# Edge layers of a graph network: edge-vector dot before the product, outer product for vector messages, new step orders, no filler matmuls

**Profile.** How to read it: one execution, slowest core, us unless ns; L and a number is a source line. 1 busy time by engine, 2 the same in 40 slices (tenths; PEclk the granted TensorE clock), 3 DMA queues, 4 the chain that set the end, 5 groups by cost and what they waited for, 6 DMA issues and landing times. The chain is left out here.

```text
span 9597.2 us, 237267 instructions
## 1 busy us (share of the span) xinstructions
PE 8263.7 (86%) x58323; PEld 7546.5 (79%) x58323; DVE 8046.9 (84%) x40247; ACT 4432.2 (46%) x16907; POOL 5281.6 (55%) x6608
## 2 busy tenths in 40 slices
PE   7999999999997999788886888857787877579998
PEld 7999999999996888667665777747777777468887
DVE  7999999999997888788886888858888888767776
ACT  5888888888884333233232333312222222122222
POOL 4666666666666777655554555544444444223433
PEclk9999999999998999899998999978888888789999
DMA  3444444444442333222222222211111111111111
GB/s 99 140 139 141 137 142 137 141 138 141 138 141 74 77 78 77 66 68 67 68 67 61 56 57 57 57 36 41 40 39 39 40 40 39 32 46 54 54 53 47
DMA packets 1015946, 758.99 MB, mean 79 GB/s; under 512 B 459288, under 2 KB 975596, under 8 KB 1015166
## 3 DMA queue, kind: packets, MB, share of 16 engines
q1 hardware_dynamic: 737918, 458.36, 18.0%
q0 software_dynamic: 164352, 162.20, 7.0%
q10 hardware_dynamic: 112896, 130.11, 3.8%
HBM read 362.07 MB, written 393.72 MB: 79 GB/s over the span
## 5 line engine op out<-in xcount | busy, mean ns | idle before, releaser
L131 PE MATMUL bank<-ident 128*128 128x128 f32 x10000 | 1471.1, 296 | 97.2 <-PEq L895 59.3
L131 PEld LDWEIGHTS bank<-ident 128*128 128x128 f32 x10000 | 1408.6, 212 | 147.4 <-issue 59.8
L748 ACT ACTIVATE nodes_x<-nodes_z 128x161 f32<-128x161 f32 x2352 | 983.6, 422 | 283.4 <-DVE nodes_z L672 281.0
L1215 POOL DMA_INDIRECT table<-edge_new,edge_into_now x600 | 734.7, 1225 | 560.9 <-issue 510.6
L826 PE MATMUL bank<-self_v,nodes_v_t 128*128 128x98 f32 x4704 | 979.1, 290 | 0.0
L1183 POOL DMA_INDIRECT edge_rows<-table,edge_ends_now x416 | 523.2, 1258 | 598.7 <-DVE edge_carry L1068 532.9
L824 PE MATMUL bank<-self_s,nodes_s_t 128*128 128x65 f32 x4704 | 838.0, 260 | 3.8 <-ACT nodes_v_t L738 3.5
L672 DVE SCALAR_TENSOR_TENSOR nodes_z<-bank,nodes_z 128x162 f32<-128x162 f32 x2352 | 795.2, 379 | 48.0 <-PE bank L826 36.9
L824 PEld LDWEIGHTS bank<-self_s,nodes_s_t 128*128 128x128 f32 x4704 | 746.9, 192 | 39.1 <-issue 10.0
L1449 ACT ACTIVATE edge_sums<-bank 125x163 f32<-125x163 f32 x600 | 151.2, 304 | 1282.3 <-PE bank L1537 1282.3
L826 PEld LDWEIGHTS bank<-self_v,nodes_v_t 128*128 128x128 f32 x4704 | 718.7, 193 | 0.0
(11 more groups left out here) (496 smaller groups left out, 29524.1 us busy)
## 6 DMA issues: line engine op xcount, KB each, us to landing
table<-nodes_z SPq DMA_DIRECT2D x784, 164.0 KB, 1.8
nodes_z<-rows SPq DMA_DIRECT2D x392, 164.0 KB, 2.7
table<-nodes_z ACTq DMA_DIRECT2D x392, 164.0 KB, 2.8
out<-nodes_res ACTq DMA_DIRECT2D x392, 160.0 KB, 1.8
nodes_v_t<-x_t SPq DMA_DIRECT2D x392, 96.0 KB, 2.1
edge_dst_row<-dst SPq DMA_DIRECT2D x300, 122.1 KB
ordered<-edge_new SPq DMA_DIRECT2D x200, 160.2 KB
edge_rows<-ordered SPq DMA_DIRECT2D x200, 160.2 KB
```

What stands on the lines that cost most here:

```text
L131: pe.matmul(banks[2 * ((n + lead) % LANES) + odd][:, 0:128], w["ident"][:, :], w["ident"][:, :], start=True, stop=True)
L748: ins = act.activation(x3[:, k, :], z[:, l + 1, k, 0:X], ACT.Square, bias=z[:, l + 1, k, MEAN:MEAN + 1], scale=-1.0, accum_out=total[:, l, ...
L1215: p.indirect_dma_start(target, bass.IndirectOffsetOnAxis(ap=e["into_now"][:, k:k + 1], axis=0), e["new"][:, n, j, :], None, bounds_check=n ...
```

**Starting point.**

| | before |
|---|---|
| median of 3 runs | 9604.85 us (9598.58 to 9606.73) |
| the profiled execution | 9598.94 us, its span 9597.2 us |
| mean granted TensorE clock | 0.948 |
| TensorE busy | 8263.7 us (86%), 58,323 instructions |
| VectorE busy | 8046.9 us (84%), 40,247 instructions |
| ScalarE busy | 4432.2 us (46%), 16,907 instructions |
| GpSimd busy | 5281.6 us (55%), 6,608 instructions |
| first and last gather of the edge layers (L1183) | 2975.3 us in layer 0, 6340.7 us in layer 2 |

**Computes.**

```python
h = act(edge_scalars @ Wfc1);  w = h @ Wfc2                       # 192 weights per edge
w0, w1, w2, w3 = w[:, :64], w[:, 64:128], w[:, 128:160], w[:, 160:192]
e0, e1 = (xs @ Wl1_0 * a)[src], (einsum('num,uv->nvm', xv, Wl1_1) * a)[src]
sh0, sh1 = edge_attr_4[:, :1], edge_attr_4[:, 1:4]
mid0 = w0 * e0 * sh0                                              # 64 scalars
mid1 = w3 * einsum('eum,em->eu', e1, sh1) / sqrt(3)               # dot with the edge vector
mid2 = w1[:, :, None] * e0[:, :, None] * sh1[:, None, :]          # outer product
mid3 = w2[:, :, None] * e1 * sh0[:, :, None]
scal, vec = segment_sum([mid0, mid1], dst), segment_sum([mid2, mid3], dst)
out_s, out_v = scal @ Wl2_s * a, einsum('num,uv->nvm', vec, Wl2_v) * a
x = layernorm(x + self_connection(x) + alpha * concat(out_s, out_v))
```

**Patch.** The dot product with the edge vector is taken on the features (`along`: `fv_y = fv * ys`, with `ys` loaded from a new transposed copy of the edge vectors), by VectorE in layer 0 and by GpSimd in layers 1 and 2, so that `msg_d` shrinks from 195 to 65 columns. The vector messages of the scalars become one outer product (`outer`), and one instruction per tile adds the rest (`combine`). The matrices of the self connection are multiplied in the step `messages`, into columns of their own, instead of in `add_up`. `keep_attr` is split: `keep_into` waits for the scatter and store of the round before. Each layer has an order and a `part` of its own, and the fillers go.

```diff
-    part = 10.70
-    order = [("load", 0.0), ("keep_attr", 0.0), ("keep_busy0", 1.41), ("turn_attr", 2.9), ("roots", 3.95), ...
-             ("combine3", 24.85), ("add_up", 25.85), ... ("widen", 32.75), ("scatter", 33.1), ("store_new", 33.1)]
-    fill = [(3, 1, 6)]
+    part = (8.60, 8.60, 8.30)[l]
+    order = [
+             ...
+             [("keep_attr", 1.53), ("load", 1.92), ("load_dst", 3.29), ("roots", 4.7), ("root_attr", 5.13),
+              ("turn_attr", 5.93), ("mask", 7.03), ("copy_attr", 7.3), ("normalize", 7.63), ("hidden1", 8.33),
+              ("turn_src", 8.92), ("gather_next", 10.22), ("copy_src", 11.45), ("activate1", 11.68),
+              ("turn_dst", 11.77), ("keep_into", 13.22), ("copy_dst", 14.0), ("linear", 15.5),
+              ("copy_linear", 17.21), ("along", 17.63), ("weights", 17.87), ("products", 19.65), ("messages", 22.83),
+              ("outer", 25.15), ("add_self", 25.25), ("combine", 26.56), ("add_up", 27.26), ("copy_sums", 29.76),
+              ("limit_count", 30.16), ("invert", 32.19), ("part_attr", 33.01), ("half_factor", 33.79),
+              ("whole_factor", 33.95), ("add_messages", 35.77), ("measure", 38.12), ("merge", 38.73),
+              ("widen", 39.22), ("store_new", 40.2), ("scatter", 41.31)],
+             ...
+    along = "pool" if l else "dve"
...
+    def along_y(eng, n, i):
+        eng.wait_ge(t["act"][n], count_at(t, i + 1, "act", "linear_copied"))
...
+        eng.tensor_tensor(e["fv_y"][:, n, :], e["fv"][:, n, :], e["ys"][:, n, :], ALU.mult
+                          ).then_inc(t[along][n], 1)
...
+                sp.dma_start(e["ys"][:, n, :], y_t[:, bass.ds(i * ROWS + W * n, W)].unsqueeze(0).broadcast_to([U, 3, W])
+                             ).then_inc(attrs_loaded[n], 16)
...
-                one(v.tensor_tensor(e["p3"][:, n, :], b[0:V, W:2 * W], e["fv"][:, n, :], ALU.mult), n)
+                one(v.tensor_tensor(e["p3"][:, n, :], b[0:V, W:2 * W], e["fv_y"][:, n, :], ALU.mult), n)
-            def combine(k):
...
-                        if k == 0:
-                            v.tensor_scalar(scalars, bank[0:P, 0:1 + S], y, None, ALU.mult)
-                            ins = v.tensor_scalar(vectors, bank[0:P, 97:193], y, None, ALU.mult)
-                        else:
-                            o = 193 + (k - 1) * (1 + S)
-                            v.scalar_tensor_tensor(scalars, bank[0:P, o:o + 1 + S], y, scalars, ALU.mult, ALU.add)
-                            mv = vectors.rearrange("p (w c) -> p c w", c=3)[:, k - 1, :]
-                            ins = v.scalar_tensor_tensor(mv, bank[0:P, 1 + S:97], y, mv, ALU.mult, ALU.add)
+            def outer(n, i):
+                v.wait_ge(t["pe"][n], count_at(t, i + 1, "pe", "messages"))
+                own = slice(J * n, J * n + J)
+                v.tensor_tensor(e["msg"][:, n, :, 1 + VS:1 + X].rearrange("p j (w c) -> p j w c", c=3),
+                                pairs[n][0:P, :, 0:U].unsqueeze(3).broadcast_to([P, J, U, 3]),
+                                e["y"][:, own, 1:4].unsqueeze(2).broadcast_to([P, J, U, 3]), ALU.mult)
+                one(v.tensor_copy(e["msg"][:, n, :, 0:1 + S], pairs[n][0:P, :, U + 1 + X:U + 2 + X + S]), n)
+            def combine(n, i):
+                after(i, n, "outer")
+                for j in range(J):
+                    ins = v.scalar_tensor_tensor(e["msg"][:, n, j, 0:1 + X], banks[2 * n + j][0:P, U:U + 1 + X],
+                                                 e["y"][:, J * n + j, 0:1], e["msg"][:, n, j, 0:1 + X],
+                                                 ALU.mult, ALU.add)
+                one(ins, n)
...
-                    ins = pe.matmul(bank[0:P, 193:388], e["p3"][:, n, c], w["msg_d"][:, :], start=True, stop=True)
+                    pe.matmul(bank[0:P, U + 1 + X:U + 2 + X + S], e["p3"][:, n, c], w["msg_d"][:, :],
+                                    start=True, stop=True)
```

More of the change, by code:

```diff
@@ L890, in edge_weights @@
         r_wav = raw("wa_v", [V, 1], wa[S:S + U, :].unsqueeze(1).broadcast_to([U, 3, 1]))
-    w["msg_a"] = sb(f"edge{l}_msg_a", [128, 1 + S + U])
+    w["msg_a"] = sb(f"edge{l}_msg_a", [128, U + 1 + VS])
     w["msg_c"] = sb(f"edge{l}_msg_c", [V, V])
-    w["msg_d"] = sb(f"edge{l}_msg_d", [V, 3 * (1 + S)])
+    w["msg_d"] = sb(f"edge{l}_msg_d", [V, 1 + S])
     with nc.Block() as block:
@@ L918, in _ @@
                                 last_factor, None, ALU.mult)
-            v.tensor_scalar(w["msg_a"][0:S, 1:1 + S], r_ss[0:S, :], fan, None, ALU.mult)
-            v.tensor_scalar(w["msg_a"][S:128, 1 + S:1 + S + U], r_vs[S:128, :], fan, None, ALU.mult)
+            v.tensor_scalar(w["msg_a"][S:128, 0:U], r_vs[S:128, :], fan, None, ALU.mult)
+            v.tensor_scalar(w["msg_a"][0:S, U + 1:U + 1 + S], r_ss[0:S, :], fan, None, ALU.mult)
+            v.tensor_scalar(w["msg_d"][:, 1:1 + S], r_sv[:, :], fan * 3 ** -0.5, None, ALU.mult)
             if wa is not None:
-                v.tensor_scalar(w["msg_a"][0:S, 0:1], r_wa[:, :], fan, None, ALU.mult)
+                v.tensor_scalar(w["msg_a"][0:S, U:U + 1], r_wa[:, :], fan, None, ALU.mult)
+                v.tensor_scalar(w["msg_d"][:, 0:1], r_wav[:, :], fan * 3 ** -0.5, None, ALU.mult)
             for c in range(3):
[L924 to L930, removed]
+                v.tensor_scalar(w["msg_c"][:, :].rearrange("p (w c) -> p c w", c=3)[:, c, :], r_vv[:, :],
+                                w["mod3"][:, c:c + 1], fan, ALU.mult, ALU.mult)
     return basis, hid
@@ L1029, in edge_buffers @@
             ("y", [P, T, 4], F32),
+            ("ys", [V, LANES, W], F32),
+            ("fv_y", [V, LANES, W], F32),
+            ("attr_now", [P, LANES, J], F32),
             ("attrs", [P, T, 64], F32),
@@ L1080, in run_sums, with edges_layer @@
     return pe.matmul(banks[2 * n + 1][0:P, 0:m], e["carry"][:, n, P:W], before, start=False, stop=True)
-def edges_layer(nc, sem, sb, banks, inp, w, e, index, tables, ordered, l, nodes, edges):
+def edges_layer(nc, sem, sb, banks, pairs, inp, w, e, index, tables, ordered, l, nodes, edges):
     basis, hid = edge_weights(nc, sem, sb, inp, w, l)
@@ L1119, in edges_layer @@
-    order = [("load_dst", 0.0)] + [(step, begin + early) for step, begin in order]
-    fill = [(3, 1, 6)]
+    part = (8.60, 8.60, 8.30)[l]
+    order = [
+             [("keep_attr", 0.75), ("turn_attr", 1.84), ("load_dst", 4.12), ("load", 5.42), ("mask", 6.43),
+              ("copy_attr", 7.84), ("normalize", 8.49), ("hidden1", 10.17), ("turn_src", 10.83),
+              ("gather_next", 11.01), ("activate1", 11.38), ("copy_src", 13.46), ("hidden2", 13.69),
+              ("keep_into", 14.99), ("turn_dst", 15.05), ("activate2", 15.62), ("copy_dst", 17.58),
+              ("linear", 18.37), ("copy_linear", 18.84), ("along", 20.64), ("weights", 21.27), ("products", 21.57),
+              ("messages", 26.55), ("outer", 26.73), ("add_self", 26.74), ("combine", 28.19), ("add_up", 30.87),
+              ("copy_sums", 31.43), ("half_factor", 33.79), ("whole_factor", 34.66), ("add_messages", 35.25),
+              ("measure", 35.5), ("merge", 38.11), ("widen", 40.24), ("scatter", 41.16), ("store_new", 42.83)],
+             [("keep_attr", 1.53), ("load", 1.92), ("load_dst", 3.29), ("roots", 4.7), ("root_attr", 5.13),
[7 more added lines that the diff above has]
+              ("widen", 39.22), ("store_new", 40.2), ("scatter", 41.31)],
+             [("roots", 1.09), ("load", 1.22), ("keep_attr", 3.97), ("turn_attr", 4.78), ("root_attr", 5.31),
+              ("mask", 5.96), ("copy_attr", 6.63), ("hidden1", 7.38), ("normalize", 7.4), ("turn_src", 9.85),
+              ("copy_src", 10.47), ("load_dst", 11.44), ("gather_next", 12.28), ("turn_dst", 12.39),
+              ("keep_into", 12.79), ("copy_dst", 12.81), ("linear", 13.46), ("activate1", 16.12),
+              ("copy_linear", 17.83), ("along", 17.98), ("weights", 19.12), ("products", 20.12), ("messages", 23.9),
+              ("outer", 24.64), ("add_self", 27.84), ("combine", 28.01), ("add_up", 29.79), ("copy_sums", 30.77),
+              ("whole_factor", 32.06), ("add_messages", 32.57), ("measure", 33.65), ("merge", 36.32),
+              ("widen", 37.92), ("scatter", 40.72)]][l]
@@ new lines, in edges_layer @@
+    done = {"pe": {"turn_attr": "attr_turned", "turn_src": "src_turned", "hidden1": "hidden1", "turn_dst": "dst_turned",
+                   "hidden2": "hidden2", "linear": "linear", "weights": "weights", "messages": "messages",
+                   "add_up": "summed"},
+            "act": {"keep_attr": "attr_kept", "copy_attr": "attr_copied", "copy_src": "src_copied",
+                    "activate1": "activated1", "copy_dst": "dst_copied", "activate2": "activated2",
+                    "copy_linear": "linear_copied", "keep_into": "into_kept",
+                    "copy_sums": "sums_copied"},
+            "dve": {"root_attr": "root_attr", "normalize": "normed", "mask": "masked", "products": "products",
```

(105 more changed lines are left out.)

27 lines of the change are left out of this document (9 added, 18 removed).

**Effect.** The edit cost 8.9% of the run time.

The changed kernel takes 10,457.9 us, the median of four runs (10,449.6 to 10,468.6), against 9,601.7 us: 856 us more, a ratio of 1.089 with a 95% interval of 1.087 to 1.091. The profiled execution took 10,449.6 us, its span is 10,447.7 us.

The account below looks back on a forecast made before the run. The prediction took GpSimd as the bound in the three edge layers: steps of 9.3, 8.8 and 8.7 us make 2,680 us instead of about 3,250, a gain of 570, so 9,040 us, range 8,930 to 9,200.

Parts of the forecast that it names:

- so GpSimd binds: Edge layers: with VectorE at about 8 us and TensorE about 7.5 per step, GpSimd's 9.2 or 8.2 us sets the step.
- waits that the order leaves: Edge layers: allowance on top of GpSimd's sums, giving steps of 9.3, 8.8 and 8.7 us in layers 0, 1 and 2.
- such a circle out of the old kernel: Layers 1 and 2: VectorE's last operation, two scatters, next root; VectorE idles 1.57 us; moving the root ahead opens it.
- The floor of GpSimd: GpSimd's operations per step: six transfers, 9.2 us, in layer 0; four transfers, root and new multiplication, 8.2 us, in layers 1 and 2.
- VectorE's shorter combine: Edge layers: sixteen narrow instructions become one outer product, one copy and two wide ones, an estimated 2 us less per step.
- The way to slower: TensorE without fillers: clock falls to half, step about 14 us, time some 10,500 us; unlikely; chance of slower overall 0.04.

**Why the prediction was wrong.**

The forecast was 9,040 us (8,930 to 9,200), faster, with 4 chances in 100 for slower. The changed kernel takes 10,458 us, against 9,602 before.

**The main cause.** The new order of layer 2 puts the load of the destination rows behind the next lane's other loads in SyncE's list, and those wait for VectorE's combine. So each lane step ran once around a closed circle: GpSimd's root (the step that reads the destination rows), products, messages, combine (10.2 us), four loads (2.4 us), landing of the destination rows (5.0 us), next root: 17.6 us where the kernel before took 10.8. Moving this one load from 11.44 to 0.5 in the list, with nothing else changed, brought the kernel to 9,526 us, 931 us less and 0.8% less than the kernel before, and the step of layer 2 to 8.1 us.

**The step that failed.** The forecast said that VectorE then needs about 8 us and TensorE 7.5, "so GpSimd binds", and allowed 0.1 to 0.6 us per step for "waits that the order leaves". For layer 2 that made 8.7 us; the step took 17.9, with GpSimd idle 60% of the time. The forecast took the fullest engine for the bound. The kernel's engines work through fixed lists, and here a circle of waits through several lists set the step, far above each engine's sum. The forecast had just read such a circle out of the old kernel (scatter, root, VectorE) and checked that the new order opens it. It did not look for new ones, though the list had `load_dst` after its reader.

**Layers 0 and 1.** The same failure, smaller: 9.3 and 8.8 us were forecast, 11.7 and 12.1 us measured. SyncE's store of the new rows there waits for VectorE's last step and holds up the loads behind it. With layer 2's load moved and this store issued by GpSimd as well, the steps fell to 10.6 and 9.1 us and the kernel to 9,141.6 us, 4.8% faster than before. That this lies inside the range of the forecast says little for it: it is another kernel, two edits on.

**The floor of GpSimd held.** The forecast had 8.2 us for layer 2 by adding GpSimd's operations. With the circle opened the step is 8.13 us, and GpSimd is full. The closeness is in part luck: the new multiplication takes 0.73 us where 1 was assumed, and the four indirect transfers with their gaps 6.4 us where about 6.1 was. In layer 0, too, GpSimd sets the step once the store has moved: its six transfers take 9.4 us with their gaps (9.2 was forecast), and the store that it now issues takes the other 1.2 of the 10.6 us.

**The combine was off the path in the old kernel.** The forecast named VectorE's shorter combine, about 2 us per step, among what the change gains. The new arithmetic in the old order, fillers included, took 9,615 us against 9,598: no gain. In that order VectorE combines while GpSimd scatters and computes the root, and would wait for the root anyway; its wait grew from 1.66 to 2.82 us per lane step. In the step of layer 1 that was read, two other terms of the loop cancel: the new multiplication on GpSimd adds 0.7 us between the scatters and the root, and the addition of the self connection, moved behind VectorE's last operation on new rows, takes 0.6 us out. In layers 0 and 2 the loop was not read.

**The way to slower named the wrong cause, and its time was nearly right by luck.** It said that without the filler matmuls the clock falls and the time becomes some 10,500 us, and called that unlikely because TensorE would stay above the 80% busy share of layer 1. In the changed kernel TensorE was busy 80% of the stretch read in layer 1, and its granted clock there was 0.79 instead of 1.00. In layer 2 the mean was 0.69, between the levels of 1.2 and 2.4 GHz, but behind the waits: TensorE idled 5.04 us in the step read there before it began again, and its products of 250 columns took 1.0 us a pair against 0.58 at full clock in the kernel before. With the six fillers per lane step put back the kernel still took 10,404 us and the clock in layer 2 stayed at 0.70. With the load moved and no fillers the clock there was 0.98. The Trainium skill (TensorE: Matmul & The Clock Gate, What's actually happening) says that "the default state is throttled, and activity releases the throttle"; these runs agree, with 0.69 in layer 2 behind waits of 5 us and 0.98 once they were gone. How much of the 17.6 us the lower clock added was not measured, since no run had the late load at full clock. An estimate from rows: TensorE's part of the circle, from 6006.64 to 6012.40, took 5.8 us, and the same instructions took 3.0 us at full clock in layer 0 of the run with the load moved (3407.40 to 3410.43), so about 2.7 us. That leaves some 15 us, far above the 8.7 that were forecast.

**What stays open.** The store on GpSimd's queue opened the circles of layers 0 and 1 but costs GpSimd, which is full there, 1.2 us per step. A place for it on a queue that neither holds up the loads nor fills GpSimd was not tried.

**What to carry to other kernels.**

Where engines run fixed lists, write down for each transfer the place of its issue, the place of its reader and what the issuing queue waits for just ahead of it; a load behind a wait on a late step can close a circle, and the step is then the length of that circle, whatever the engines' sums say. Time saved on an engine counts only if its next waiter starts sooner: look at what the engine does while the slower partner works. A falling TensorE clock next to long waits should be tested as an effect first, by removing the wait.

**What the runs showed of the hardware that had not been expected.**

The destination rows, 250 rows of 656 bytes, were read by the waiting GpSimd 5.0 us after their issue in layer 2 of the changed kernel, behind four smaller loads (4 to 122 KB) on the same queue. In one step of layer 1, with layer 2's load moved, ScalarE, which stood waiting for them, began 6.4 us after the issue. The Trainium skill (DMA: Bandwidth & Descriptors, Anatomy of one DMA — SWDGE (gpsimd) path) gives about 2.0 us plus the bytes at 436 GB/s, from which 164,000 bytes make an estimate of 2.4 us. That fit is for transfers issued by GpSimd, one by one, and this load was issued by SyncE behind four others; for this kernel the measurement, twice as long, decides.

Each indirect transfer of 125 rows takes GpSimd about 1.2 to 1.4 us, with 0.3 us idle ahead of it in nearly every row that was read (87 us ahead of 284 transfers in 500 us of layer 0, with the store moved). The store of the new rows (160 KB), issued by GpSimd, took 1.22 us of it, where 0.6 had been expected. The multiplication of 96 by 250 elements took 0.71 us on GpSimd and 0.40 on VectorE (medians, changed kernel).

Six fillers per lane step hardly lifted the clock where the waits were long: 0.83 in layer 1 and 0.70 in layer 2 with the late loads, against 0.79 and 0.69 without fillers.
